# Plane copies of paired blocks on ScalarE, home tiles reloaded one by one, down products spread one, two, one among the seven

## The diff under test

The splits and joins of the paired blocks move from VectorE to ScalarE. The first block of the first pair is normalised in its home tile, which is then read again from memory tile by tile once its attention halves are made; the first two attention tiles move into the last chunks of the fourth block. The second pair's preparation steps come a chunk later for a part, its home load waits for the sixth chunk. The low half of the operand A22 goes to GpSimd, its high half is made first. The four tiles of a down product, two and two among the seven before, stand one, two, one.

```diff
-        homes = {0: (at("home4", 140, [P, T, D], F32), at("home5", 148, [P, T, D], F32)),
-                 1: (at("home6", 48, [P, T, D], F32), at("home7", 140, [P, T, D], F32))}
-        pair = [at("pair_a", 188, [P, T, D], F32), at("pair_b", 196, [P, T, D], F32)]
+        home4 = at("home4", 188, [P, T, D], F32)
+        homes = {0: (home4, at("home5", 148, [P, T, D], F32)),
+                 1: (at("home6", 48, [P, T, D], F32), at("home7", 188, [P, T, D], F32))}
+        pair = [at("pair_a", 140, [P, T, D], F32), at("pair_b", 196, [P, T, D], F32)]
+        def normed(q, i):
+            return home4 if q == 0 and i == 0 else pair[i]
...
         q_plan = [
-            ("x0 x1 H D9 A0 x2 D10 A1 x3 C9 +0 A2 +1 J1 x4 A3 +2 +3 La x5 D0 Sa A4 +4 J2 x6 A5 +5 R0 J3 x7 X0 X1 A6 +6 X2 X3 A7 +7 Lb D1 D3 "
+            ("D9 A0 x2 r2 D10 +0 A1 x3 r3 +1 J1 C9 A2 x4 H +2 A3 x5 +3 La D0 J2 Sa A4 +4 x6 A5 +5 R0 J3 x7 X0 X1 A6 +6 X2 X3 A7 +7 Lb D1 D3 "
              "Sb C10 D4 Z D6 R1 D7 W").split(),
...
         PAIR_STEPS = [
...
-            {1: ["stats0"], 2: ["norm0", "split00", "stats1"], 3: ["split01", "norm1", "join00"], 4: ["split02", "join01"],
-             5: ["split03", "join02"], 6: ["split10", "join03"], 7: ["split11", "join10"], 8: ["split12", "join11"],
-             9: ["split13", "join12"], 10: ["join13"]},
+            {2: ["stats0"], 3: ["norm0", "split00"], 4: ["split01", "join00", "stats1"], 5: ["split02", "join01", "norm1"],
+             6: ["split03", "join02"], 7: ["split10", "join03"], 8: ["split11", "join10"], 9: ["split12", "join11"],
+             10: ["split13", "join12"]},
...
# SyncE
-            sp.wait_ge(xt_hi_done, attention_count(0, 0))
+            sp.wait_ge(attn_done, attention_count(0, 1))
...
-            for c in KEPT[:4]:
+            for c in KEPT[:1]:
                 load_kept(0, c)
             turn_pair(0, [(1, T - 1)])
+            for c in KEPT[1:4]:
+                load_kept(0, c)
...
                 if ahead:
+                    load_pair(s + 1, 0, 4 + 2 * (s + 1))
                     load_pair(s + 1, 1, 5 + 2 * (s + 1))
-                    load_pair(s + 1, 0, 4 + 2 * (s + 1))
-                    sp.wait_ge(out_stored[1], 16 * (s + 2))
-                    load_home(s + 1, 0)
                 for c in range(C - 1):
                     if ahead:
                         turn_tiles(s + 1, c)
+                    if ahead and c == 5:
+                        sp.wait_ge(out_stored[1], 16 * (s + 2))
+                        load_home(s + 1, 0)
...
# GpSimd, between
+                    if step == "Z":
+                        pool.wait_ge(x2_hi_done, operand_count(q, 4, True))
+                        low(op_lo[OP_A22][:], kept_b[:], op_hi[OP_A22][:]).then_inc(a22_lo_done, 1)
...
# ScalarE
+            def pair_split(q, i, t):
+                m = tile_count(q, i, t) - 3 * T
+                act.wait_ge(ln1_done, tile_count(q, i, t))
+                act.wait_ge(x_planes_stored, 16 * (m - 1))
+                act.copy(x_planes[:], normed(q, i)[:, t, :].bitcast(U16).rearrange("p (d h) -> p h d", h=2)).then_inc(x_split, 1)
+            def pair_join(q, i, t):
+                act.wait_ge(x_planes_turned[t % 2], 16 * ((tile_count(q, i, t) - 3 * T - 1) // 2 + 1))
+                act.copy(normed(q, i)[:, t, :].bitcast(U16).rearrange("p (k s h) -> p k h s", k=K, h=2),
+                         x_turned[t % 2][:].rearrange("p k (h s) -> p k h s", h=2)).then_inc(x_joined, 1)
             def pair_steps(q, c):
                 for step in PAIR_STEPS[q].get(c, []):
                     if step[:4] == "norm":
                         pair_normalise(q, int(step[4]))
+                    elif step[:5] == "split":
+                        pair_split(q, int(step[5]), int(step[6]))
+                    elif step[:4] == "join":
+                        pair_join(q, int(step[4]), int(step[5]))
+            def reload_tile(t):
+                act.wait_ge(xt_lo_done, attention_count(0, t))
+                act.dma_start(home4[:, t, :], xb_dram[4][:, t, :]).then_inc(x_tile_loaded[t], 16)
...
                     pair_steps(0, c)
+                    if c == C - 2:
+                        attention_high(0, 0)
+                        attention_high(0, 1)
+                    elif c == C - 1:
+                        reload_tile(0)
+                        reload_tile(1)
...
                     elif kind == "H":
                         act.wait_ge(up_done, fourth.count(C, C - 1))
-                        for t in range(T):
-                            act.dma_start(homes[0][0][:, t, :], xb_dram[4][:, t, :]).then_inc(x_tile_loaded[t], 16)
                         act.dma_start(homes[0][1][:], xb_dram[5]).then_inc(home_loaded[1], 16)
...
+                        act.copy(op_hi[OP_A22][:], kept_b[:]).then_inc(x2_hi_done, 1)
                         for op, made in ((OP_S2, 3), (OP_S3, 6), (OP_S1, 6)):
...
-                        act.copy(op_hi[OP_A22][:], kept_b[:]).then_inc(x2_hi_done, 1)
...
# TensorE, seven_products
                     product(s, 2, c)
                     if c:
                         down_a_tile(s, c - 1, 0)
-                        down_a_tile(s, c - 1, 1)
...
                     product(s, 7, c)
+                    if c:
+                        down_a_tile(s, c - 1, 1)
+                        down_a_tile(s, c - 1, 2)
...
                     product(s, 5, c)
                     if c:
-                        down_a_tile(s, c - 1, 2)
                         down_a_tile(s, c - 1, 3)
...
# VectorE: pair_steps, "J" of between
-                elif step[:5] == "split":
...
-                    dve.tensor_copy(x_planes[:], halves_of(pair[i][:, t, :])).then_inc(x_split, 1)
-                elif step[:4] == "join":
...
-                    joined(pair[i][:, t, :], x_turned[t % 2]).then_inc(x_joined, 1)
...
-                    pair_steps(0, c, ("norm", "spli", "join", "stat"))
+                    pair_steps(0, c, ("norm", "stat"))
...
+                    if c == C - 2:
+                        attention_low(0, 0)
+                        attention_low(0, 1)
...
-                        low(op_lo[OP_A22][:], kept_b[:], op_hi[OP_A22][:]).then_inc(x2_lo_done, 1)
```

More of the change, by code:

```diff
@@ L124, in preln_attention_ghost_ffn @@
         op_whole = [at(f"op_whole{i}", w_at[i] + 6, [P, 2, BT], F32) for i in range(7)]
-        kept_b = at("kept_b", 188, [P, 2, BT], F32)
+        kept_b = at("kept_b", 140, [P, 2, BT], F32)
         kept_a = at("kept_a", 180, [P, K, BT], F32)
@@ L279, in preln_attention_ghost_ffn @@
         b_kept = sem("b_kept")
+        a22_lo_done = sem("a22_lo_done")
         s_made = sem("s_made")
@@ L644, in preln_attention_ghost_ffn @@
         q_plan = [
-            ("x0 x1 H D9 A0 x2 D10 A1 x3 C9 +0 A2 +1 J1 x4 A3 +2 +3 La x5 D0 Sa A4 +4 J2 x6 A5 +5 R0 J3 x7 X0 X1 A6 +6 X2 X3 A7 +7 Lb D1 D3 "
+            ("D9 A0 x2 r2 D10 +0 A1 x3 r3 +1 J1 C9 A2 x4 H +2 A3 x5 +3 La D0 J2 Sa A4 +4 x6 A5 +5 R0 J3 x7 X0 X1 A6 +6 X2 X3 A7 +7 Lb D1 D3 "
              "Sb C10 D4 Z D6 R1 D7 W").split(),
-            ("A0 +0 x2 F Y A1 +1 x3 A2 +2 x4 A3 +3 La x5 D0 Sa A4 +4 x6 A5 +5 R0 x7 X0 X1 A6 +6 X2 X3 A7 +7 Lb D1 D2 Sb D3 D4 Z D5 R1 "
+            ("A0 +0 x2 F Y A1 +1 x3 A2 +2 x4 A3 +3 La x5 D0 Sa A4 +4 x6 A5 +5 R0 J3 x7 X0 X1 A6 +6 X2 X3 A7 +7 Lb D1 D2 Sb D3 D4 Z D5 R1 "
              "D6 D7 D8 D9 D10 W").split(),
@@ L652, in preln_attention_ghost_ffn @@
         Q_BANKS = [range(0, 4), range(0, 4), (5, 6, 7, 4)]
-        last_at = [188, 192, 196, 200, w_at[9], w_at[9] + 6, w_at[10], w_at[10] + 6] + early[:3]
+        last_at = [140, 144, 196, 200, w_at[9], w_at[9] + 6, w_at[10], w_at[10] + 6] + early[:3]
         h_slot_last = [(at(f"h_slot_last_hi{c}", kib, [P, BT], F32R), at(f"h_slot_last_lo{c}", kib + 2, [P, BT], F32R))
@@ L679, in turned2_count, with operand_count @@
             return K * (3 + 2 * q + i) + k + 1
-        def operand_count(q, i):
-            return K * 4 + 9 * q + i + 1
+        def operand_count(q, i, high=False):
+            return K * 4 + (9 if high else 8) * q + i + 1
         def split_tiles():
@@ L892, in load_pair @@
             def load_pair(q, i, n):
-                sp.dma_start(pair[i][:], xb_dram[n]).then_inc(x_loaded[i], 16)
+                sp.dma_start(normed(q, i)[:], xb_dram[n]).then_inc(x_loaded[i], 16)
             def load_home(q, i):
@@ L998, in _ @@
                 sp.wait_ge(s_made, 6 * (s + 1))
-                sp.wait_ge(x2_lo_done, operand_count(s, 8))
+                sp.wait_ge(x2_lo_done, operand_count(s, 7))
+                sp.wait_ge(a22_lo_done, s + 1)
                 if ahead:
+                    load_pair(s + 1, 0, 4 + 2 * (s + 1))
                     load_pair(s + 1, 1, 5 + 2 * (s + 1))
-                    load_pair(s + 1, 0, 4 + 2 * (s + 1))
-                    sp.wait_ge(out_stored[1], 16 * (s + 2))
-                    load_home(s + 1, 0)
                 for c in range(C - 1):
@@ L1334, in pair_normalise @@
```

(51 more changed lines are left out.)

## What the kernel has to compute

```python
q, k, v = (einsum('bse,ef->bsf', layernorm(x), W) for W in (Wq, Wk, Wv))      # x: (2, 2048, 512)
weights = softmax(einsum('bes,bfs->bef', qT, kT) / sqrt(16), axis=-1)         # 512 x 512 for each sequence
x = x + einsum('bse,ef->bsf', swap(einsum('bef,bfs->bes', weights, vT)), Wo)
gate, up = (einsum('bsh,oh->bso', layernorm(x), lut[idx]) for idx in (gate_idx, up_idx))   # 1376 wide
x = x + einsum('bsh,oh->bso', silu(gate) * up, lut[down_idx])
```

## The kernel as it stood

| what | value |
|---|---|
| median of three runs | 1040.34 us (1039.06 to 1042.17) |
| profiled execution, its own time | 1040.25 us |
| span of the profile | 1038.1 us |
| mean granted TensorE clock | 0.988 |
| PE busy | 971.8 us (94%) |
| DVE busy | 697.4 us (67%) |
| ACT busy | 484.8 us (47%) |
| POOL busy | 130.9 us (13%) |

### One profiled run, no edit

How to read it: one execution, slowest core, us unless ns; L and a number is a source line. 1 busy time by engine, 2 the same in 40 slices (tenths; PEclk the granted TensorE clock), 3 DMA queues, 4 the chain that set the end, 5 groups by cost and what they waited for, 6 DMA issues and landing times.

```text
span 1038.1 us, 12621 instructions
## 1 busy us (share of the span) xinstructions
PE 971.8 (94%) x4384; PEld 792.5 (76%) x4384; DVE 697.4 (67%) x1313; ACT 484.8 (47%) x767; POOL 130.9 (13%) x126
## 2 busy tenths in 40 slices
PE   6989989999999999999999679889999999999998
PEld 5878868787888778888787458667776887777777
DVE  6889989899999733233478946775556655545541
ACT  5889998888899522212133314333222431222210
POOL 2333300000000000111133200021111000111110
PEclk9999999999999999999999889999999999999999
DMA  7989712301112272553766683776677733665551
GB/s 250 211 186 157 122 40 89 127 8 49 49 69 72 105 280 92 190 148 102 223 229 223 234 252 126 259 239 217 218 219 232 286 130 143 221 224 183 182 205 59
DMA packets 117102, 172.61 MB, mean 166 GB/s; under 512 B 52320, under 2 KB 71408, under 8 KB 112368
## 3 DMA queue, kind: packets, MB, share of 16 engines
q1 hardware_dynamic: 80240, 95.51, 28.4%
q10 hardware_dynamic: 27936, 69.87, 20.5%
q0 software_dynamic: 8864, 6.43, 4.6%
HBM read 103.29 MB, written 66.26 MB: 163 GB/s over the span
## 4 chain that ended last, share of the span: by engine, by line
PE 55%; DVE 23%; ACT 8%; issue 7%; DMA 4%; ACTq 2%; POOL 1%; SPq 0%; DVEq 0%
PE bank L1575 18%; PE bank L1566 16%; PE bank L1798 11%; PE bank L1508 7%; DVE part L1881 3%; DVE bn L1858 2%; DVE picked L1881 2%; ACTq L1370 1%; DMA ring_comb<-comb_scratch 1%; DVE ha_lo L1900 1%; ACT ha_hi L1439 1%; POOL rstd L1068 1%; ACT part L1143 1%; DVE w_whole L2169 1%; ACT comb_hi L1324 1%
## 5 line engine op out<-in xcount | busy, mean ns | idle before, releaser
L1143 ACT ACTIVATE part<-high_bit,lut,lut_step 128x512 f32<-128x512 uint8 x198 | 152.9, 809 | 10.7 <-DVE part L1881 8.6
L1566 PE MATMUL bank<-x2t_hi,w_hi 128*128 128x512 f32 (+1 forms) x352 | 137.5, 391 | 3.2 <-DVE x2t_lo L1978 3.2
L1566 PE MATMUL bank<-x2t_lo,w_hi 128*128 128x512 f32 (+1 forms) x352 | 137.1, 389 | 0.0
L1566 PE MATMUL bank<-x2t_hi,w_lo 128*128 128x512 f32 (+1 forms) x352 | 137.1, 389 | 0.0
L1798 PE MATMUL bank<-op_hi,ring_comb 128*128 128x512 f32 (+1 forms) x352 | 108.8, 390 | 3.6 <-DVE u L2331 2.3
L1881 DVE COPY_PREDICATED part<-bit_mask,part 128x512 f32<-128x512 uint8 x132 | 98.0, 742 | 1.4 <-ACT part L1143 1.4
L1798 PE MATMUL bank<-op_hi,ring_plain 128*128 128x512 f32 (+1 forms) x264 | 81.5, 390 | 0.9 <-DVE op_whole L2286 0.9
L1798 PEld LDWEIGHTS bank<-op_hi,ring_comb 128*128 128x128 f32 (+1 forms) x352 | 65.1, 185 | 19.1 <-issue 2.7
L1566 PEld LDWEIGHTS bank<-x2t_hi,w_hi 128*128 128x128 f32 (+1 forms) x352 | 65.2, 185 | 18.3 <-issue 4.0
L1566 PEld LDWEIGHTS bank<-x2t_lo,w_hi 128*128 128x128 f32 (+1 forms) x352 | 65.2, 185 | 14.9
L1566 PEld LDWEIGHTS bank<-x2t_hi,w_lo 128*128 128x128 f32 (+1 forms) x352 | 65.2, 185 | 14.4
(11 more groups left out here) (253 smaller groups left out, 2227.2 us busy)
## 6 DMA issues: line engine op xcount, KB each, us to landing
ring_comb<-comb_scratch ACTq DMA_DIRECT2D x44, 512.0 KB, 7.2
ring_plain<-plain_scratch ACTq DMA_DIRECT2D x44, 384.0 KB, 3.6
x_planes_scratch<-x_planes SPq DMA_DIRECT2D x24, 256.0 KB, 4.4
comb_scratch<-comb_hi ACTq DMA_DIRECT2D x11, 512.0 KB, 2.7
comb_scratch<-comb_lo ACTq DMA_DIRECT2D x11, 512.0 KB, 3.7
h_scratch<-hb_hi SPq DMA_DIRECT2D x22, 256.0 KB, 6.9
h_scratch<-hb_lo SPq DMA_DIRECT2D x22, 256.0 KB, 7.4
xg<-in_L_attn_x ACTq DMA_DIRECT2D x5, 1024.0 KB, 6.1
```

The source lines that it names most:

```text
L1143: act.activation(tile, high, ACT.Identity, bias=entry, scale=step).then_inc(leaf_made, 1)
L1566: last = pe.matmul(tile[0:n, :], a, x, start=(k == 0 and j == 0), stop=(k == K - 1 and j == 2))
```

## Expected

VectorE, not TensorE, was taken to set the pace where the fourth block's gate and up products run. Gains of 7 + 5 + 3 = 15 us gave 1025 us, range 1013 to 1037.

## Measured

Faster: a run takes 0.69% less time than it did.

| what | before | after |
|---|---|---|
| median (lowest to highest) | 1041.05 us (1039.06 to 1042.17, 4 runs) | 1033.58 us (1032.81 to 1034.44, 4 runs) |
| ratio, 95% interval | | 0.9931 (0.9912 to 0.9949) |
| profiled execution, its span | 1040.25, 1038.1 us | 1032.81, 1030.9 us |
| mean granted TensorE clock | 0.988 | 0.988 |
| busy PE, DVE, ACT, POOL | 971.8, 697.4, 484.8, 130.9 us | 973.4, 677.9, 519.9, 137.2 us |

What follows compares the result with a forecast made beforehand.

Steps and rivals of the forecast that it cites:

- 7 us for the copies: Fourth block's gate and up products: splits and joins on ScalarE free VectorE about 2.5 us per chunk; 7 us counted.
- 5 for the home tile: 600 to 620 us: an attention product waits for the late-loaded home tile; reloading tile by tile brings it earlier; 5 us.
- 3 for the clock: Three stretches from 560 to 620 us: granted clock 0.93, 0.84, 0.80 costs about 6 us; 3 us come back.
- a step counted at nothing: Spread of the down products: the first stays behind the same low half, waiting 12.5 us in 18 pieces; no gain.
- The rival that the prediction named: In-order ScalarE stands at joins, delaying silu and high halves in eighteen chunks, 0.6 us each; near 1047 us; slower 0.09.

## Review

### Why the kernel was faster, and why by half of the forecast

The prediction was 1025 us, 15 us under the kernel before; measured were 1033.58 us, 7.5 us under it (ratio 0.9931, 0.9912 to 0.9949). The direction was right and the time lies inside the stated range, but the sum of 7 us for the copies, 5 for the home tile and 3 for the clock was twice too large. The copies' gain hangs on a step that the prediction did not count, the home tile's passed on to later waits, the clock gave nothing back, and a step counted at nothing seems to cost time.

**Main cause.** The plane copies off VectorE and the first attention halves made before the last chunk are both needed. TensorE then goes from the last gate and up products through the first four attention products (580 to 602 us) without a stop. Its wait there for the first attention product fell from 3.6 us to none, that for the third from 7.3 us to none, that for a down product from 6.0 to 3.7 us. With the copies put back on VectorE alone the kernel took 1039.1 us (ratio 0.9991); with the first halves made late again alone, 1038.2 us (0.9981); with the copies moved alone in the kernel before, 1041.85 us (1.0025, slower). By the ratios none kept more than about a fourth of the gain. Whether these two steps suffice is not shown: the third product's wait went with a third step, a combined weight moved behind the first sums, and no run has the two without it.

**The copies take 2.5 us of VectorE in each chunk; 7 us come back.** The cost was mis-sized, and the gain does not come by itself. By the medians the copies put back cost 5.5 us and the late halves 4.6 us, together more than the 7.5 us that the whole change gained, so each needs the other; and the prediction has no term for the early halves. The split's row of 1.78 us was mostly a wait for GpSimd. In the kernel before it began at 560.46 us, 1.2 us before GpSimd's subtraction ended (first row); with GpSimd at rest the same copy took 0.69 us (second row):

```profile
559.88 1.81 POOL L1063 TENSOR_TENSOR h_lo<-h_whole,h_hi 128x512 fp32r<-128x512 f32 x1 [5.01 <-ACT h_hi L1357]
...
615.82 0.69 DVE L2201 COPY x_planes<-pair_b 128x1024 uint16<-128x1024 uint16 x1
```

With the split gone, the next VectorE row beside such a subtraction took 2.28 us instead of 1.22 (kernel after):

```profile
574.26 1.78 POOL L1073 TENSOR_TENSOR h_lo<-h_whole,h_hi 128x512 fp32r<-128x512 f32 x1 [6.91 <-ACT h_hi L1389]
...
574.84 2.28 DVE L2214 TENSOR_TENSOR w_whole<-w_hi,w_lo 128x1024 f32<-128x1024 f32 x1
```

So the copies' own cost was 0.69 + 0.75 = 1.4 us a chunk, while on ScalarE they cost 1.03 + 1.35 = 2.4 us, where the prediction estimated 2.1. The wait that they shortened gave 2.3 us (6.0 to 3.7). Moved alone they brought the first attention product forward by only 1 us: they stand ahead of the first attention halves on ScalarE and take there about what they saved.

**The home tile's late load makes the wait of 7.3 us; 5 us come back.** The wait did go, but not because of the load; that it went is luck, as the change also moves the step that made it. Just ahead of the first home sum VectorE made the fourth tile's low half and then a combined weight, from 608.3 to 613.4 us. With the weight moved behind the first two sums and the first sum ahead of that half, and the load still late, the first sum came at 602.7 us instead of 613.4 and the wait was gone. The kernel then took 1038.24 us (0.9989, 0.9977 to 1.0001), not clear of the noise, and not 5 us less: the weight holds up the fifth attention tile's halves instead, a new wait of 3.8 us. A wait at the same place, 2.6 us, stands in the changed kernel. The profile's word "issue" for the releaser meant that none had been found, not a load.

**Of the slow clock's 6 us, 3 come back.** None came. The three slow stretches, 8.6 us by clock shortfall, became five slices at 0.91, 9.0 us. Each of the five falls to half the clock behind a wait of TensorE, of 3.7, 2.1, 3.0, 2.4 and 1.9 us; the last four of these waits were shorter or not there before.

**The spread of the down products, counted at nothing.** It seems to cost. With two and two put back the kernel took 1029.66 us, 3.9 us less by the medians (ratio 0.9907, 0.9885 to 0.9928, which just overlaps the changed kernel's). The spread leaves one tile less, about 0.7 us, between the fifth product and the next down product, and where a block's statistics stand in VectorE's row (3.0 us, from 678.7 to 681.7 us) TensorE waits longer: at most 2.4 us with the spread and 1.7 us without. From the first of the seven products to the last group of down products TensorE took 350.1 us with the spread and 347.0 without, and in that stretch two slices at 0.91 with the spread are at 1.00 without, 3.6 us by shortfall. That the longer waits lowered the clock there is the likely reading, from one profile each, not shown.

**Where the rest went.** TensorE came to its first down product from stored halves 19.4 us early, more than the 15 us forecast. Of this 1.8 us are scatter from before the changed steps, and in the profiles of two kernels that are alike up to there (with two and two put back, with A22's low half back on VectorE) the lead is 17.6 and 15.8 us. Yet all three start the first of the seven products between 643.2 and 643.5 us: 8.2 us were given back by there, and 4.0 us more by the last group of down products, against 0.9 us with two and two put back. The steps up to the seven products are paced by chains over VectorE, ScalarE and GpSimd that did not get shorter: the combined weight before the fifth tile's halves (a wait of 2.6 us), the second norm (2.1 us), and the operand sums (3.0 us instead of 0.9). The last is the change's own: GpSimd's low half of A22 stretches VectorE's subtraction beside it from 1.23 to 3.31 us. GpSimd's row ran from 636.95 to 640.14 us, and VectorE's, begun at 637.92, ended 1.1 us after it. The Trainium skill, SBUF — State Buffer, section Who interferes with whom, says that VectorE and GpSimd share one pair of ports under an exclusive lock. The rows agree with that. Put back on VectorE, A22's low half left the median where it was (1034.15 us, 0.9929, 0.9906 to 0.9953), since a wait of 2.3 us for VectorE came back in the first chunk.

The rival that the prediction named, ScalarE standing at joins until planes land, is not what is seen: of the 16 joins on ScalarE in the changed kernel none waited for planes. What held work back was the copies' place ahead of the first attention halves, and only where those were late. The rival's price does not add up either: eighteen times 0.6 us on 1040 us is 1051 us, not 1047, unless a part of the gain is kept.

No run takes apart the home tiles' reload one by one or the second pair's later preparation.

### What to carry to other kernels

Gains of steps that stand one behind the other on a path don't add up: put each back alone, and count a lead where the next chain ends, not where it arises. Where a row on VectorE runs beside GpSimd, take its length from a place where GpSimd rests (here 0.69 us for 1.78), for the stretched part can move to the next row. Where the profile names no releaser, read what the other engine did just before the releasing operation; a step moved in the order can be the whole wait.

### What the runs showed of the hardware

- VectorE's two-input operations on 1024 columns go from about 1.2 to 2.28 and 3.31 us beside GpSimd's subtractions of 1.78 and 3.19 us, and end about 1.1 us after them.
- The strided 16-bit copies of 1024 columns take 1.03 us (split) and 1.35 us (join) on ScalarE, against 0.69 and 0.74 us on VectorE.
- The mean granted clock is 0.988 in both kernels, though TensorE's largest waits went. In the changed kernel the clock was at half behind single waits of TensorE of 3.7, 2.1, 3.0, 2.4 and 1.9 us (a product of 512 columns read 0.63 us there and 0.39 us at the full clock); behind a wait of 2.2 us, and with two and two put back behind two of 1.7 us, the products ran at the full clock. Behind the wait of 2.6 us they ran at the full clock in the changed kernel and at half with two and two put back.
